# First expert layer of a mixture-of-experts stage in three float32r products instead of one float32 product

## The chip, the core and the metric

The kernel runs on one core of a Trainium2 chip. The metric is the device time of one execution in microseconds, the median of several runs. TensorE (PE in the profile) multiplies, ScalarE (ACT), VectorE (DVE) and GpSimd (POOL) work elementwise, and SyncE (SP) issues most of the transfers. PEld is TensorE's weight load, which is shown on a row of its own.

## The reference

The input is x of 8 x 512 tokens with 256 features. Three blocks follow each other, each with a residual sum and a layer norm behind it:

```
x = layernorm(x + attention(x))                 # 16 heads, with its own inner residual and norm
x = layernorm(x + cross_attention(x, ctx, phi)) # one head of 256, three score biases from phi
x = layernorm(x + experts(x))
```

The experts: router logits are x @ router_w.T over 8 experts; each token takes the two best, weighted by a softmax over the two logits. One expert is

```
h1 = gelu(x @ w1[e].T + b1[e])     # 256 -> 1024
y  = h1 @ w2[e].T + b2[e]          # 1024 -> 256
```

All data is float32.

## The kernel before, in words

The kernel is one program with a queue of instructions written out by hand for each engine; the engines wait for each other by counting semaphores, and the order in each queue is the order of the code.

**First stage.** The 4096 tokens are 32 units (UNITS) of 128. One loop iteration works on seven units at once, each at another step (LEADS, line 379): `front` projects q, k and v, `peak` finds the maxima of scores, `row` moves them, `soft` does scores and exponentials, `attn` finishes attention, `cross` is cross-attention, and `route` the router. `soft` is unit n, `attn` n-1, `cross` n-2, `route` n-3. An iteration has 16 steps k, and every engine has its work for step k in functions `side(k, ...)`. The last three iterations, `soft.off` = UNITS, UNITS+1 and UNITS+2, are the drain: only `attn`, `cross` and `route` still have a unit. Each routed token row is written twice to `sorted_x` in DRAM, at its place in the region of each of its two experts, by indirect DMAs of POOL (line 634).

**Splitting w2.** The second expert layer already runs in three float32r products. Its weights are loaded once (8 MB), and 16 half experts are split during the last iterations: ACT writes the rounded `w2_high` (line 1007, places in `HIGHS`), DVE writes the rest `w2_low` = w2 - w2_high (line 1210, places in `LOWS`).

**Between the stages.** DVE counts tokens per expert and makes a table of 71 tiles (TILES) of 128 rows, each of one expert (lines 1222 to 1257; the last of them raises `s_tab`). Meanwhile POOL writes eight blocks of padding rows behind the experts' regions by indirect DMA, each after the landing of the one before (line 645), and it comes to its tile loop only when all eight have landed.

**Second stage.** 71 tiles, in a loop (`run_tiles`, line 421). In the iteration of tile t:

- SP fetches the rows of tile t+3 and the 1 MB of w1 for tile t+2 (lines 529, 537). `w1f` has two buffers.
- PE transposes the two halves of the rows of t+1 (line 857), runs the first layer of t (line 868), and the second layer of t-1 (lines 884 to 886). The first layer holds a 128 x 128 block of w1 as weights and streams the 128 rows of the tile past it: 8 blocks of hidden features times 2 blocks of input features, 16 products in float32. The second layer holds 128 x 128 of the hidden values as weights and streams 256 columns of w2: 8 blocks times three products (high x high, high x rest, rest x high), 24 in float32r.
- ACT does eight gelus of 128 x 128 (line 1026) and two rounding copies of 128 x 512 to `hidden_high` (line 1032). `hidden` has two buffers.
- DVE copies the transposed rows of t+1 out of PSUM (line 1268, `prepare`), makes `hidden_low` in two halves (line 1276), and weighs and adds the bias of t-1's result (lines 1285, 1290).
- POOL adds the result of t-1 to `sums` in DRAM by an indirect DMA (line 659), each after the landing of the one before.

**End.** Rows of `sums` are read back, normalised and stored.

## Time and profile before

| what | value |
|---|---|
| median of 3 runs | 1415.43 us (1414.59 to 1419.85) |
| the profiled execution | 1422.76 us |
| its span, first to last instruction | 1420.9 us |
| PE busy | 1262.7 us, 89% of the span |
| PEld busy | 898.9 us, 63% |
| DVE busy | 854.8 us, 60% |
| ACT busy | 788.3 us, 55% |
| POOL busy | 391.3 us, 28% |

The page of the profile shows the span in 40 slices of 35.5 us. In the row of PE the first slices up to about 850 us read 9, then come slices of 8, 7 and 4 (the drain and the table), and from about 900 us to the end of the second stage they read 9 again. PE's busy time is modelled with overlapping matmuls, so 89% does not say that PE works at its peak. How much time one matmul takes in a dense run is read from the distance of two starts.

### The profile page before, as it was taken

How to read it: one execution, taken by the hardware profiler on the slowest of the kernel's cores; microseconds unless marked ns; L12 is line 12 of the kernel's file. 1: busy time of each engine (PE TensorE's matmuls, PEld its weight loads, DVE VectorE, ACT ScalarE, POOL GpSimd, SP SyncE). 2: the span in 40 equal slices, each digit the busy share in tenths (PEclk: the TensorE clock that was granted, in tenths of full speed). 3: DMA queues.
4: the chain of work that ended last, by engine and by line, in shares of the span. 5: the costliest groups of instructions: out<-in, count | busy, mean ns of one | idle time of the engine just before them, and what ended most of it. 6: DMA issues, size and time to landing. Idle time of an engine off the chain costs nothing. (4 is left out here: it accounts for less than half of the span.)

```text
span 1420.9 us, 31647 instructions
## 1 busy us (share of the span) xinstructions
PE 1262.7 (89%) x9430; PEld 898.9 (63%) x9431; DVE 854.8 (60%) x2348; ACT 788.3 (55%) x1625; POOL 391.3 (28%) x560
## 2 busy tenths in 40 slices
PE   3689999999999999999999874779999999999990
PEld 1334555555555555555555432779999999999990
DVE  2567887878787878787878465324334334334334
ACT  0056666666666676666666761435555555555444
POOL 3012233333323232323232323222222222222223
PEclk8699999999999999999999885789999999999995
DMA  5233423232332323232321311656666666666646
GB/s 145 83 113 135 130 71 102 82 96 85 92 92 90 94 80 105 70 114 70 109 68 58 134 42 56 203 154 187 206 199 186 207 198 188 207 196 187 208 126 244
DMA packets 102383, 185.13 MB, mean 130 GB/s; under 512 B 30768, under 2 KB 69936, under 8 KB 92048
## 3 DMA queue, kind: packets, MB, share of 16 engines
q1 hardware_dynamic: 88512, 164.85, 35.8%
q0 software_dynamic: 13776, 19.09, 6.4%
q8 instruction: 50, 0.82, 0.2%
q14 instruction: 45, 0.37, 0.1%
HBM read 125.68 MB, written 31.93 MB: 111 GB/s over the span
## 5 line engine op out<-in xcount | busy, mean ns | idle before, releaser
L997 ACT ACTIVATE b_arena<-p_pe 128x1024 f32<-128x1024 f32 x256 | 262.0, 1023 | 203.8 <-PE p_pe L820 199.9
L1215 DVE TENSOR_REDUCE b_nmx<-p_pm 128x2 f32<-128x1024 f32 x256 | 311.8, 1218 | 74.1 <-PE p_pm L815 72.6
L815 PE MATMUL p_pm<-b_halves 32*128 32x512 f32 x1024 | 193.4, 453 | 32.0 <-DVE b_nmx L1215 19.8
L659 POOL DMA_INDIRECT sums<-b_vx,b_kept x71 | 110.1, 1551 | 351.8 <-DVE b_vx L1290 247.3
L820 PE MATMUL p_pe<-b_halves 32*128 32x512 f32 x1024 | 190.5, 448 | 4.0 <-ACT b_arena L997 4.0
L884 PE MATMUL p_pv<-b_w_high,b_hidden_high 128*128 x568 | 165.3, 291 | 0.0
L815 PEld LDWEIGHTS p_pm<-b_halves 32*128 32x128 f32 x1024 | 79.7, 188 | 130.4 <-DVE b_nmx L1215 79.6
L886 PE MATMUL p_pv<-b_w_high,b_hidden_low 128*128 x568 | 161.1, 284 | 0.0
L885 PE MATMUL p_pv<-b_w_low,b_hidden_high 128*128 x568 | 160.1, 282 | 0.0
L1290 DVE SCALAR_TENSOR_TENSOR b_vx<-p_pv,b_kept,b_bw 128x256 f32<-128x256 f32 x71 | 34.3, 484 | 194.9 <-DMA sums<-b_vx,b_kept 194.8
L1026 ACT ACTIVATE b_vx<-p_pe,b_b 128x128 f32<-128x128 f32 x280 | 79.8, 368 | 115.6 <-PE p_pe L868 115.5
L1026 ACT ACTIVATE b_xin<-p_pm,b_b 128x128 f32<-128x128 f32 x288 | 82.1, 368 | 107.6 <-PE p_pm L868 107.6
L868 PE MATMUL p_pe<-b_x2t,b_arenaf 128*128 128x128 f32 x1120 | 132.7, 277 | 8.9 <-DVE b_x2t L1268 8.9
L868 PE MATMUL p_pm<-b_x1t,b_arenaf 128*128 128x128 f32 x1152 | 136.9, 278 | 0.2 <-DVE b_x1t L1268 0.2
L589 POOL TENSOR_TENSOR b_rs<-b_ve,b_half 128x1 f32<-128x1 f32 x96 | 60.0, 625 | 277.3 <-DVE b_ve L1063 277.3
L868 PEld LDWEIGHTS p_pe<-b_x2t,b_arenaf 128*128 128x128 f32 x1120 | 129.6, 194 | 9.2 <-DVE b_x2t L1268 9.2
L868 PEld LDWEIGHTS p_pm<-b_x1t,b_arenaf 128*128 128x128 f32 x1152 | 133.7, 195 | 0.6 <-DVE b_x1t L1268 0.6
L840 PE MATMUL p_pv<-b_arena 128*17 128x512 f32 x1024 | 128.8, 597 | 0.0
L884 PEld LDWEIGHTS p_pv<-b_w_high,b_hidden_high 128*128 128x128 f32 x568 | 108.3, 191 | 0.0
L885 PEld LDWEIGHTS p_pv<-b_w_low,b_hidden_high 128*128 128x128 f32 x568 | 107.2, 189 | 0.0
L886 PEld LDWEIGHTS p_pv<-b_w_high,b_hidden_low 128*128 128x128 f32 x568 | 106.6, 188 | 0.0
L820 PEld LDWEIGHTS p_pe<-b_halves 32*128 32x128 f32 x1024 | 77.6, 185 | 12.8 <-ACT b_arena L997 8.2
(164 smaller groups left out, 2137.6 us busy)
## 6 DMA issues: line engine op xcount, KB each, us to landing
b_arenaf<-in_w SPq DMA_DIRECT2D x71, 1024.0 KB, 5.0
b_halves<-b_arena SPq DMA_DIRECT2D x128, 128.0 KB
b_xg<-sorted_x SPq DMA_DIRECT2D x71, 129.0 KB, 4.0
b_halves<-b_arena SPq DMA_DIRECT2D x32, 256.0 KB
b_phi<-in_phi SPq DMA_DIRECT2D x32, 256.0 KB, 2.9
b_arena<-in_w SPq DMA_DIRECT2D x8, 1024.0 KB, 5.2
values<-b_xg SPq DMA_DIRECT2D x32, 136.0 KB, 1.7
b_arena<-values SPq DMA_DIRECT2D x128, 34.0 KB, 2.1
```

The source lines that it names most:

```text
L589: pool.tensor_tensor(rs[:, which:which + 1], ve[:, which:which + 1], half[:], ALU.pow).then_inc(done, 1)
L659: pool.indirect_dma_start(sums, bass.IndirectOffsetOnAxis(ap=kept[:, t.r, 1:2].bitcast(U32), axis=0), yo[:, t.r % 2, :], None, bounds_chec ...
L815: done = nc.tensor.matmul(pm[:, i, :], q[peak.r][r, j * P:j * P + P], k[peak.r][r, :], start=first, stop=last)
L820: done = nc.tensor.matmul(pe_[:, i, :], k[soft.r][r, j * P:j * P + P], q[soft.r][r, :], start=first, stop=last)
L840: nc.tensor.matmul(osum[OW * h:OW * h + VW, :], vs[:, u.r, h, jj * VW:jj * VW + VW], prob[:, (jj * HEADS + h) * S:(jj * HEADS + h + 1) * S ...
L868: last = nc.tensor.matmul(hbank[:, c // 4, (c % 4) * P:(c % 4) * P + P], w1f[:, t.r % 2, e * FF + c * P:e * FF + c * P + P], xT[:, e, :], ...
L884: nc.tensor.matmul(pv[:, o.r % 2, 0:E], h, high, start=c == 0, stop=False)
L885: nc.tensor.matmul(pv[:, o.r % 2, 0:E], h, rest, start=False, stop=False)
L886: last = nc.tensor.matmul(pv[:, o.r % 2, 0:E], low, high, start=False, stop=c == FC - 1)
L997: act.activation(prob[:, c0:c0 + 2 * S], pe_[:, :, :].rearrange("p a s -> p (a s)"), ACT.Exp, scale=0.25).then_inc(s_exp, 1)
L1026: last = act.activation(hidden[t.r % 2][:, c * P:c * P + P], (pm, pe_)[t.r % 2][:, c // 4, (c % 4) * P:(c % 4) * P + P], ACT.Gelu, bias=b1 ...
L1215: dve.tensor_reduce(nmx[:, peak.r % 2, c0:c0 + NJ + 1:NJ], pm[:, :, :], AX.X, ALU.max, negate=True).then_inc(s_red, 1)
```

## The change

- The first layer runs in three float32r products too: 8 x 2 x 3 = 48 instead of 16. The weights are still the 128 x 128 blocks of w1, and the 128 rows of the tile are streamed.
- w1 is split in every tile: ACT writes `w1_high` (128 x 1024 twice a tile, one buffer), DVE overwrites w1 in place with the rest `w1f_low` (128 x 1024 twice a tile). The fetch of w1 becomes two transfers of 512 KB.
- The transposed rows are split: ACT writes `xg_high` from PSUM, DVE `xg_low`. DVE's plain copy goes.
- `hidden` has one buffer; its rounding copy moves from ACT to POOL, ahead of the indirect DMA of the tile.
- The places of the w2 split (`HIGHS`, `LOWS`) change, and dummy float32 products (`turn_over`, places in `WARM`) are put into PE's queue in the drain: 26, 29 and 20 in its three iterations, 20 behind it and 18 behind the wait for the table.
- The load of b2 moves into the drain's second iteration; the result buffer `yo` moves to `cx` and `y2`.

```diff
-                if not t.among_first(2):
-                    sp.wait_ge(s_fh, at(2 * t.n - 2))
-                sp.dma_start(w1f[:, t.r % 2, :].rearrange("p (k f) -> p k f", k=ET),
-                             a["w1"][bass.ds(expert, 1)].rearrange("o p k f -> p (o k) f")).then_inc(s_fw[t.r], 16)
+                for c in range(2):
+                    bank = slice(c * FF // 2, (c + 1) * FF // 2)
+                    if not t.among_first(2):
+                        sp.wait_ge(s_fh, at(2 * t.n - 3 + c))
+                    sp.dma_start(w1f[:, t.r % 2, :, bank],
+                                 a["w1"][bass.ds(expert, 1)].rearrange("o p k f -> p (o k) f")[:, :, bank]).then_inc(s_fw[c][t.r], 16)
...
             def scatter(t):
 
+                if t.real():
+                    for c in range(2):
+                        bank = slice(c * FC * P // 2, (c + 1) * FC * P // 2)
+                        pool.wait_ge(s_fg, at(2 * t.n + 1 + c))
+                        if not t.among_first(2):
+                            pool.wait_ge(s_fy, at(t.n - 1))
+                        pool.nop(nofuse=True)
+                        pool.tensor_copy(hidden_high[t.r % 2][:, bank], hidden[:, bank]).then_inc(s_fe, 1)
                 t = t.plus(-1)
...
+            def turn_over(times):
+
+                for _ in range(times):
+                    nc.tensor.matmul(pm[:, 0, 0:P], identf[:], identf[:], start=True, stop=True)
...
             run(iteration)
 
+            turn_over(20)
             pe.wait_ge(s_w2l, len(SPLITS))
             pe.wait_ge(s_tab, 1)
+            turn_over(18)
...
                     for c in range(FC):
-                        if c % 4 == 0 and not t.among_first(2):
-                            pe.wait_ge(s_fg, at(2 * t.n - 3 + c // 4))
+                        if c % 4 == 0:
+                            pe.wait_ge(s_w1l, at(2 * t.n + 1 + c // 4))
+                            if not t.among_first(2):
+                                pe.wait_ge(s_fg, at(2 * t.n - 3 + c // 4))
+                        bank = hbank[:, c // 4, (c % 4) * P:(c % 4) * P + P]
                         for e in range(ET):
-                            last = nc.tensor.matmul(hbank[:, c // 4, (c % 4) * P:(c % 4) * P + P],
-                                                    w1f[:, t.r % 2, e * FF + c * P:e * FF + c * P + P], xT[:, e, :],
-                                                    start=e == 0, stop=e == ET - 1)
+                            high = w1_high[:, e, c * P:c * P + P]
+                            nc.tensor.matmul(bank, high, xh[:, e, :], start=e == 0, stop=False)
+                            nc.tensor.matmul(bank, high, xl[:, e, :], start=False, stop=False)
+                            last = nc.tensor.matmul(bank, w1f_low[:, t.r % 2, e, c * P:c * P + P], xh[:, e, :], start=False, stop=e == ET - 1)
...
+                for half in range(2):
+                    if t.real():
+                        act.wait_ge(s_fh, at(2 * t.n + 1 + half))
+                        if not t.first():
+                            act.wait_ge(s_fl, at(2 * t.n - 1 + half))
+                        for c in range(4 * half, 4 * half + 4):
+                            last = act.activation(hidden[:, c * P:c * P + P], (pm, pe_)[t.r % 2][:, half, (c % 4) * P:(c % 4) * P + P],
+                                                  ACT.Gelu, bias=b1[:, bass.ds(expert * FC + c, 1)])
                         last.then_inc(s_fg, 1)
...
+                    if n.real():
+                        bank = slice(half * FF // 2, (half + 1) * FF // 2)
+                        act.wait_ge(s_fw[half][n.r], at(16 * n.b + 16))
+                        if not n.first():
+                            act.wait_ge(s_fh, at(2 * n.n - 1 + half))
+                        act.activation(w1_high[:, :, bank], w1f[:, n.r % 2, :, bank], ACT.Copy).then_inc(s_w1h, 1)
...
+                for c in range(2):
+                    if n.real():
+                        bank = slice(c * FF // 2, (c + 1) * FF // 2)
+                        dve.wait_ge(s_w1h, at(2 * n.n + 1 + c))
+                        dve.tensor_tensor(w1f_low[:, n.r % 2, :, bank], w1f[:, n.r % 2, :, bank],
+                                          w1_high[:, :, bank].bitcast(F32), ALU.subtract).then_inc(s_w1l, 1)
+                    if t.real():
+                        bank = slice(c * FC * P // 2, (c + 1) * FC * P // 2)
+                        dve.wait_ge(s_fe, at(2 * t.n + 1 + c))
+                        dve.tensor_tensor(hidden_low[t.r % 2][c][:], hidden[:, bank],
+                                          hidden_high[t.r % 2][:, bank].bitcast(F32), ALU.subtract).then_inc(s_fl, 1)
...
+        LOWS = [(UNITS - 2, 6)] * 2 + [(UNITS - 1, 6)] * 4 + [(UNITS, 6)] * 5 + [(UNITS + 1, 6)] * 4 + [(UNITS + 2, 6)]
+        WARM = [{2: 6, 3: 3, 6: 3, 7: 3, 10: 4, 11: 3, 14: 3}, {2: 10, 3: 4, 4: 2, 6: 3, 10: 5, 11: 2, 14: 3}, {3: 12, 8: 2, 11: 6}]
```

## Rows read from the trace of the kernel before

**Rows 1.** Windows: stretch, its length, busy us (instructions) per engine, granted clock, DMA share, GB/s.
```profile
860.00:870.00 10.00, 7.17 (x18) 4.34 (x18) 2.08 (x6) 3.00 (x8) 2.90 (x3) 0.50 0.11 40
...
1000.00:1200.00 200.00, 200.00 (x1746) 200.00 (x1745) 78.67 (x213) 105.70 (x303) 46.52 (x31) 1.00 0.65 197
```

**Rows 2.** Timeline of PE, one tile of the second stage: start, duration, engine, line, operands.
```profile
1102.33 0.38 PE L857 MATMUL p_pz<-b_identf,b_xg 128*128 128x128 f32 x2
1102.55 3.74 PE L868 MATMUL p_pe<-b_x2t,b_arenaf 128*128 128x128 f32 x32
1106.04 0.37 PE L884 MATMUL p_pv<-b_w_high,b_hidden_high 128*128 x1
1106.24 0.28 PE L885 MATMUL p_pv<-b_w_low,b_hidden_high 128*128 x1
...
1108.97 0.38 PE L857 MATMUL p_pz<-b_identf,b_xg 128*128 128x128 f32 x2
```

**Rows 3.** Groups of weight loads by shape, whole span: busy, mean ns, idle before.
```profile
L868 PEld LDWEIGHTS p_pm<-b_x1t,b_arenaf 128*128 128x128 f32 x1152 | 133.7, 195 | 0.6 <-DVE b_x1t L1268 0.6
L884 PEld LDWEIGHTS p_pv<-b_w_high,b_hidden_high 128*128 128x128 f32 x568 | 108.3, 191 | 0.0
L766 PEld LDWEIGHTS p_pv<-b_chosen,b_onesb 128*128 128x128 bf16 x32 | 3.2, 100 | 0.4
```

**Rows 4.** Timeline of PEld in the first stage: float32r loads after idle, and the router's.
```profile
509.64 0.18 PEld L815 LDWEIGHTS p_pm<-b_halves 32*128 32x128 f32 x1 [0.22 <-issue]
...
509.75 0.18 PEld L815 LDWEIGHTS p_pm<-b_halves 32*128 32x128 f32 x1
...
510.45 0.52 PEld L792 LDWEIGHTS p_pv<-b_rw,b_x2t 128*128 128x128 f32 x4 [0.51 <-issue]
```

**Rows 5.** Groups by shape on ACT, DVE and POOL: busy, mean ns, idle before.
```profile
L1026 ACT ACTIVATE b_xin<-p_pm,b_b 128x128 f32<-128x128 f32 x288 | 82.1, 368 | 107.6 <-PE p_pm L868 107.6
L1007 ACT ACTIVATE b_w_high<-b_arena 128x1024 fp32r<-128x1024 f32 x16 | 16.2, 1046 | 0.0
...
L1210 DVE TENSOR_TENSOR b_w_low<-b_arena,b_w_high 128x1024 fp32r<-128x1024 f32 x16 | 19.3, 1218 | 1.5 <-ACT b_w_high L1007 1.5
...
L616 POOL TENSOR_TENSOR b_arena<-b_arena 128x512 fp32r<-128x512 f32 x32 | 41.5, 1296 | 135.1 <-ACT b_arena L942 135.0
```

**Rows 6.** Timeline from the table to the first tiles, and the last product.
```profile
890.32 0.18 DVE L1257 TENSOR_SCALAR b_table<-b_tabf 1x71 int32<-1x71 f32 x1
...
899.07 6.08 PE L868 MATMUL p_pm<-b_x1t,b_arenaf 128*128 128x128 f32 x32 [0.19 <-DVE b_x1t L1268]
...
940.95 4.32 PE L868 MATMUL p_pe<-b_x2t,b_arenaf 128*128 128x128 f32 x20 [8.94 <-DVE b_x2t L1268]
...
1384.04 0.28 PE L884 MATMUL p_pv<-b_w_high,b_hidden_high 128*128 x1
```

**Rows 7.** Timeline of POOL: first two and last of eight padding blocks, first result.
```profile
887.91 0.97 POOL L645 DMA_INDIRECT sorted_x<-b_pad,b_padto  x1 [0.30 <-issue]
891.36 0.97 POOL L645 DMA_INDIRECT sorted_x<-b_pad,b_padto  x1 [2.47 <-DMA sorted_x<-b_pad,b_padto]
...
929.19 0.97 POOL L645 DMA_INDIRECT sorted_x<-b_pad,b_padto  x1 [5.16 <-DMA sorted_x<-b_pad,b_padto]
935.99 1.57 POOL L659 DMA_INDIRECT sums<-b_vx,b_kept  x1 [5.83 <-DMA sorted_x<-b_pad,b_padto]
```

**Rows 8.** Timelines in the drain and the first stage: PE's cross scores, DVE's attention sum.
```profile
507.40 1.88 PE L742 MATMUL p_pz<-b_kx,b_qxt 128*128 128x512 f32 x4
...
846.60 2.35 DVE L1210 TENSOR_TENSOR b_w_low<-b_arena,b_w_high 128x1024 fp32r<-128x1024 f32 x2
848.87 0.41 DVE L1121 TENSOR_TENSOR b_y<-p_pz,b_xb 128x256 f32<-128x256 f32 x1
...
865.01 3.75 PE L742 MATMUL p_pz<-b_kx,b_qxt 128*128 128x512 f32 x4 [0.81 <-ACT b_qxt L953]
```

More of the change, by code:

```diff
@@ L233, in build_decoder @@
         kept = sb("kept", [P, 4, 2], F32)
-        w1f = arenaf[:, :].rearrange("p (a f) -> p a f", a=2)
-        xgt = x1t, x2t
-        hidden = [xin[:, :, :].rearrange("p u e -> p (u e)"), vx[:, FC * P:2 * FC * P]]
+        w1f = arenaf[:, :].rearrange("p (a k f) -> p a k f", a=2, k=ET)
+        w1f_low = rounded("w1_low", 2 * ET * FF, "arenaf")[:, :].rearrange("p (a k f) -> p a k f", a=2, k=ET)
+        w1_high = rounded("w1_high", ET * FF, "vx")[:, :].rearrange("p (k f) -> p k f", k=ET)
+        xg_high, xg_low = ([rounded(f"xg_{part}{g}", E, under)[:, :].rearrange("p (e t) -> p e t", e=ET) for g, under in enumerate(names)]
+                           for part, names in (("high", ("x1t", "x2t")), ("low", ("cxt", "qxt"))))
+        hidden = xin[:, :, :].rearrange("p u e -> p (u e)")
         hidden_high = [rounded(f"hidden_high{g}", FC * P, "kx", g * FC * P) for g in range(2)]
@@ L239, in build_decoder @@
         bw = sb("bw", [P, E], F32)
-        yo = vx[:, 0:2 * E].rearrange("p (a e) -> p a e", a=2)
+        yo = cx, y2
         tot = arena1[:, 0:GROUPS * LAST * E].rearrange("p (a e) -> p a e", e=E)
@@ L998, in iteration @@
                     side(k, st_)
-                    part = split(HIGHS, soft, k)
-                    if part:
-                        i, e, c, words = part
+                    for i, e, words in split(HIGHS, soft, k):
                         act.wait_ge(s_w2[e], 16)
@@ L1014, in tile @@
             def tile(t):
[L1016 to L1032 removed]
+                n = t.plus(1)
@@ L1205, in iteration @@
                     prompt(k, st_)
-                    part = split(LOWS, soft, k)
-                    if part:
-                        i, e, c, words = part
+                    for i, e, words in split(LOWS, soft, k):
                         dve.wait_ge(s_w2h, i + 1)
```

88 lines of the change are left out of this document (37 added, 51 removed).

## The prediction

> **What bounds the kernel now.** I read the page's 40 slices first: PE reads 9 from about 900 us on, while DVE reads 3 and 4 and ACT 4 and 5. The windows confirm it: in 200 us of the second stage PE and its weight load are busy for all 200.00 us, DVE for 78.67, ACT for 105.70, POOL for 46.52, at granted clock 1.00, the 2.4 GHz level [rows 1]. So the second stage, 71 tiles, is bound by PE, and a change of PE's work per tile counts in full while the others stay below one tile's period.
>
> The timeline of PE gives the tile [rows 2]: transposes at 1102.33, first layer at 1102.55, second layer at 1106.04, next transposes at 1108.97. That is 0.22 + 3.49 + 2.93 = 6.64 us, and 71 x 6.64 = 471.4 us. The first layer is 32 records (two for each of 16 float32 products), 3.49 / 32 = 109 ns apart. In the second layer 23 steps of float32r products lie between 1106.24 and 1108.97: 119 ns each.
>
> **The steady state: what sets the distance of two products.** The new first layer has 48 float32r products of 128 columns. The hope is that 128 columns take half of what the second layer's 256 take, 60 ns. But each product has its own weight load of 128 x 128, even where the same block is used twice in a row: the second layer's first line has 568 loads for 568 products, and its second line, with the same weights, loads them again (one load to each product in the window, 1745 to 1746) [rows 1, 3]. How long does a float32r weight load keep the loader busy?
>
> - Its mean is 191 ns, like float32's 195 and unlike bfloat16's 100 [rows 3].
> - That is not time spent behind a running product: at 509.64, after 0.22 us of idleness, a float32r load took 0.18, and the next one for the same quarter of the array began 0.11 us later [rows 4].
> - The router streams only 8 columns, so its products are nearly nothing; its four loads still took 0.52 us in all. With 0.19 for one, (0.52 - 0.19) / 3 = 110 ns from one to the next [rows 3, 4].
>
> So a load of 128 columns occupies the loader for 107 to 110 ns, float32r or not. Where the products last as long as the loads (both layers now), this is hidden: loads run beside products. With 128 columns in one pass the product is shorter than its load, and the load sets the distance. The lower end is 107 ns. The upper end within this theory is the 119 ns of the float32r pairs, if the 10 ns above float32's 109 belong to the load and not to the 256 columns. No row tells these apart; I take the middle, 113 ns. First layer after: 48 x 0.113 = 5.42 us instead of 3.49, that is +1.93 us per tile (1.65 to 2.22), and 71 x 1.93 = **+137 us** (117 to 158). The period becomes 8.57 us.
>
> The Trainium skill, "TensorE: Matmul & The Clock Gate", section "Weight-path perf modes", says that fast weight load is on for 128 weights of any type but FP32. If float32r counts as such a type, its loads would be short and the hope would come true. The bfloat16 row (100 ns) agrees with the rule; the float32r row (191 ns) speaks against it for this type. I go by the row; what the rule would give is the first rival.
>
> **Do the others stay below 8.57 us?** Per tile [rows 5]:
> - ACT: eight gelus of 0.29 net (four ran in 1.14), 2.3 us, two splits of w1 of 1.05, a PSUM copy of about 0.38: 4.8 us. It loses two copies of 0.63.
> - DVE: two w1 subtractions of 1.22, two hidden ones of 0.69, and about 1.5 of small ones: 5.3 us.
> - POOL: no row has its copy of 128 x 512. Below is the 0.54 us of its memset of that size, above the two-input 1.30 of line 616; I take 1.0, nearer to the operation of the same operands. Twice that and the indirect DMA of 1.57 [rows 7]: 3.6 us, 4.2 at the upper end.
>
> The chain through the single `w1_high` also fits. Half h of the first layer ends; ACT does four gelus (1.17), splits w1 (1.05), DVE subtracts (1.22): 3.5 us later half h of the next tile's weights is ready, while PE comes back to that half only after the other half, the second layer and the transposes, 2.7 + 2.9 + 0.2 = 5.8 us. The hidden chain (gelu, POOL, DVE: 1.2 + 1.0 + 0.7 = 2.9 us) has a whole first layer more. Both waits added are therefore covered by PE, with 2.3 us to spare. Queued behind POOL's copies is only the indirect DMA, which has 8.57 - 3.6 us free. Transfers move the same bytes over more time. All this costs nothing.
>
> **The start of the second stage.** Before: the table is ready at 890.5, the first layer starts at 899.07, 8.6 us later, takes 6.08 instead of 3.74 us as the clock is still low, and then PE stands still for 8.94 us before 940.95 [rows 6], because a result could not be scattered: POOL was still writing padding blocks, the last issued at 929.19, and free at 935.99 [rows 7]. With the low clock behind that pause (about 2 us), the last product starts at 1384.04 and ends near 1384.3 [rows 6]: 890.5 + 471.4 + 22.4.
>
> After: POOL's rounding copies of tile 0 stand behind the same eight padding blocks in its queue. DVE waits for them in its iteration of tile 0, between the two halves of tile 1's weights. So PE can do the first layer of tile 0 and half of tile 1's, and then stands until POOL is free. The first layer starts 10.3 us behind the table (ACT splits x, 0.4, and w1, 1.05, DVE subtracts, 1.22, less DVE's copy of before). Half of tile 1's weights costs a wait of about 1.9 us, as the gelu table load (1.3) and four gelus stand ahead of the split. PE stops some 20.5 us behind the table. When is POOL free? Unladen a padding block took 3.45 us (887.91 to 891.36), laden the others 5 to 7 [rows 7]. While PE stands, no w1 is fetched, so I take four laden and four unladen: 36 us instead of 48, until some 34 us behind the table; copy, subtraction and w1 subtraction bring PE's start to 37. Loss: 10.3 + 1.9 + 16.5 + 2 (low clock again) = 30.7 instead of 22.4 us: **+8 us** (0 if all blocks go unladen, +18 if none does).
>
> **The drain.** Its matmuls run at granted clock 0.50, the 1.2 GHz level [rows 1]: the cross scores take 3.75 us instead of 1.88 [rows 8]. If the dummies hold the clock up, three such groups give back about 5 us. The w2 subtractions stand ahead of the attention sum in one place (2.35 us at 846.60, the sum at 848.87 [rows 8]) and of two more steps of the same chain, some 4 us; at their new place, step 6, DVE mostly waits for PE's scores anyway. Against this stand the dummies themselves, 218 ns each at the high clock, 75 of them in the iterations, mostly in idle gaps: 2 us. Together **-7 us** (-11 to 0; were the clock not to rise, dummies of 0.43 us would eat the gain). The last 18 dummies (3.9 to 7.7 us) lie in the 7.3 us in which PE waits for the first rows anyway, and warm the clock for tile 0.
>
> **The end.** Scatters used to queue behind a shorter period; with 8.57 us they don't: **-3 us** (-5 to 0).
>
> **Sum.** 137 + 8 - 7 - 3 = +135. On the profiled execution's own 1422.76 us that is 1558; the median of the runs shown stands 7.3 us lower, so I forecast **1551 us**. The two ends of the load's price move this by 20 us, start, drain and end by some 20 more: 1505 to 1595 for this case. Chance 0.83.
>
> **Rivals.**
> - *Short float32r loads (faster).* Place: the first layer of every tile. If the distance were 60 ns, half the second layer's, the first layer would take 2.9 us, PE 6.03 us, and the w1 chain (F+5.8, as above, with halves of 1.45) and DVE's 5.3 us would hold the period near 6.1: 71 x -0.54 = -38 us, with +12 at the start (PE stands longer), -7 and -3: -36, about **1379 us**. It decides once the distance falls below 73 ns, where the forecast's sum is back at 1415 (each ns is 48 x 71 = 3.4 us, and 136 / 3.4 = 40). For it: the second layer's 119 ns could be 107 of columns and 12 of something short. Against it: the 0.11 us from load to load in rows 4. Chance 0.10. (The Trainium skill's page above, section "Back-to-back issue gap", states 81 ns for sustained pairs at 128 columns; by that the first layer would be 3.89 us, and the time about 1442 us, still slower than before.)
> - *Four passes for short streams.* If float32r with 128 columns went at plain float32's pace, 2 x 109 = 218 ns, the first layer would be 10.5 us: 71 x 5.04 = +358 on the forecast, about **1909 us**. For it: no row has float32r with under 256 columns. Against it: none shows such a step. Chance 0.04.
> - *Load and product one after the other.* 107 + 54 = 161 ns: +2.3 us x 71 = +164, **1715 us**. Against it: the second layer would then need 214 ns a product and takes 119. Chance 0.03.
>
> **How the numbers follow.** The predicted time is the likeliest case's. 1500 to 1600 holds 0.83 of which a few hundredths are lost at its ends, so close to 8 in 10; stretching it to the rivals would only add empty space. Faster by over 0.5% (7 us, about what a measurement can tell from no change): the first rival with a distance below 71 ns, 0.08. Within 0.5%: the same rival at 71 to 75 ns, 0.02. Slower, all else: 0.90.
>
> **What would show it.** Right: first-layer products 107 to 119 ns apart in PE's timeline, weight loads busy all through with 48 of about 190 ns; a period near 8.6 us; ACT and DVE idle for 3 us a tile; PE idle some 16 us once, near 905 to 920 us, with DVE's `hidden_low` waiting for POOL behind the padding blocks; clock 1.00 in the drain, and the table some 7 us earlier. Wrong: a distance near 60 ns with shorter loads (first rival), or near 218 ns; or a PE that waits in every tile for `w1_low` or `hidden_low`, which would mean that one of the two chains is longer than its rows say.

## The result and the profile after

The changed kernel takes 1545.17 us (median of 4 runs, 1540.25 to 1549.64), the kernel before 1415.01 us beside it (1414.51 to 1419.85): a ratio of 1.0904 with an interval of 1.0864 to 1.0944, **130 us slower**. The forecast was 1551 us. The profiled execution took 1549.64 us with a span of 1547.8, against 1422.76 and 1420.9 before; the two spans differ by 126.9 us, and that is what the traces have to account for.

The page of the kernel after, engines first, then the groups that are new (group: line, engine, operation, operands, count | busy us, mean ns | idle before, releaser):

```profile
PE 1417.0 (92%) x10790; PEld 1056.5 (68%) x10791; DVE 1010.1 (65%) x2490; ACT 862.4 (56%) x1696; POOL 478.1 (31%) x702
...
L1312 DVE TENSOR_TENSOR b_w_low<-b_arenaf,b_w_high 128x1024 fp32r<-128x1024 f32 x142 | 174.5, 1230 | 261.9 <-ACT b_w_high L1065 261.9
...
L1065 ACT ACTIVATE b_w_high<-b_arenaf 128x1024 fp32r<-128x1024 f32 x142 | 152.3, 1073 | 0.0
...
L667 POOL CAST b_hidden_high<-b_xin 128x512 fp32r<-128x512 f32 x142 | 88.9, 626 | 169.4 <-ACT b_xin L1057 167.3
...
L897 PEld LDWEIGHTS p_pe<-b_xg_high,b_w_high 128*128 128x128 f32 x560 | 109.9, 196 | 11.6 <-DVE b_w_low L1312 11.6
```

The float32r weight load of the first layer takes 196 ns, as float32's did (195, [rows 3]). ScalarE's split (1073) and VectorE's (1230) cost what the same shapes cost for w2 [rows 5]; POOL's rounding copy is cheaper than I took it, 626 ns.

Windows of the kernel after (stretch, length, busy us and instructions per engine, granted clock, DMA share, GB/s), beside [rows 1]:

```profile
1000.00:1200.00 200.00, 200.00 (x1755) 200.00 (x1754) 113.21 (x211) 109.10 (x264) 66.16 (x72) 1.00 0.57 157
```

PE is busy for the whole of it at the full clock, DVE and ACT little over half of it. The second stage is still bound by PE, as in [rows 1]. Its timeline over one tile, beside [rows 2] (start, duration, engine, line, operands):

```profile
1199.27 0.31 PE L897 MATMUL p_pm<-b_xg_high,b_w_high 128*128 128x128 f32 x1
...
1199.75 0.27 PE L898 MATMUL p_pm<-b_xg_low,b_w_high 128*128 128x128 f32 x1
...
1204.55 0.28 PE L899 MATMUL p_pm<-b_xg_high,b_w_low 128*128 128x128 f32 x1
1204.66 0.34 PE L913 MATMUL p_pv<-b_w_high,b_hidden_high 128*128 x1
...
1207.59 0.38 PE L883 MATMUL p_pz<-b_identf,b_xg 128*128 128x128 f32 x2
```

From 1199.75 to 1204.55 lie 43 steps: 111.6 ns from product to product. First layer 5.39 us, second layer 2.93 as before, transposes 0.13 of their own (the next tile's first product starts at 1207.72). The transposes, one pair a tile, give the period. Those of 33 tiles earlier begin at 929.01:

```profile
929.01 0.38 PE L883 MATMUL p_pz<-b_identf,b_xg 128*128 128x128 f32 x2
```

(1207.59 - 929.01) / 33 = 8.442 us. The single tile of [rows 2] gave 6.64 us before; the transposes of 62 tiles of that kernel, 955.95 to 1368.46, give 6.653. The steady state thus cost 71 x (8.442 - 6.653) = 127.0 us.

The start of the second stage, beside [rows 6, 7]: timelines of DVE, PE and POOL from the table on (in square brackets the idle time before and what ended it).

```profile
881.51 0.18 DVE L1288 TENSOR_SCALAR b_table<-b_tabf 1x71 int32<-1x71 f32 x1
```

```profile
889.19 0.44 PE L883 MATMUL p_pz<-b_identf,b_xg 128*128 128x128 f32 x2 [3.09 <-DMA b_xg<-sorted_x]
...
892.48 0.45 PE L897 MATMUL p_pm<-b_xg_high,b_w_high 128*128 128x128 f32 x1 [1.58 <-DVE b_w_low L1312]
...
894.22 0.42 PE L899 MATMUL p_pm<-b_xg_high,b_w_low 128*128 128x128 f32 x1
...
919.84 0.48 PE L897 MATMUL p_pe<-b_xg_high,b_w_high 128*128 128x128 f32 x1 [11.42 <-DVE b_w_low L1312]
```

```profile
914.11 0.97 POOL L652 DMA_INDIRECT sorted_x<-b_pad,b_padto  x1 [4.43 <-DMA sorted_x<-b_pad,b_padto]
916.94 1.16 POOL L667 CAST b_hidden_high<-b_xin 128x512 fp32r<-128x512 f32 x2 [1.86 <-DMA sorted_x<-b_pad,b_padto]
```

The table is ready at 881.7, the first layer starts 10.8 us later, and its first products lie (894.22 - 892.48) / 8 = 0.2175, and from there on 0.213 us apart: the clock is at the 1.2 GHz level. POOL is held by its padding blocks until 916.9, VectorE's `hidden_low` waits 14.99 us for it, and the weights of tile 1's second half wait behind that on VectorE: PE stands for 11.42 us. The pause is as forecast in kind, with other sizes. The clock comes back late (windows, columns as above):

```profile
903.00:919.00 16.00, 5.42 (x26) 5.23 (x24) 1.42 (x2) 2.52 (x7) 4.07 (x5) 0.50 0.33 99
...
927.00:929.00 2.00, 2.00 (x17) 2.00 (x16) 1.53 (x2) 0.44 (x1) 0.24 (x1) 0.89 0.77 267
```

The last product ends near 1514.3, which is 881.7 + 71 x 8.442 + 33.2. Before, from the table (890.5) to the last product's end (1384.55), it was 21.7 us over 71 x 6.653: the start costs 11.5 us more. From there to the end of the span pass 33.5 us (before 36.4).

**The balance of the two spans.** Steady state +127.0; start +11.5; drain -12.0 (from the end of the last attention sums of the first stage to the table 46.4 us instead of 58.4); end -2.8; and +3.1 that the first stage itself took in this one execution, in code that the change doesn't touch (it is there at the first attention sums already, which begin at 84.74 instead of 81.59). Sum +126.8, measured +126.9.

That last term matters below. In the profiled executions of the kernels of this study the last attention sums end anywhere between 828.5 and 835.3 us; it is 835.26 in the kernel after and 831.57 in experiment 4, whose edit lies wholly behind that point. Two times that differ by a few us can differ by that alone. Parts of this size are therefore read from the traces, from the last attention sums or the table on.

### The profile page after: what moved, and what is told of

Read it like the earlier page. It is cut to its first block, busy times and chain, and to the rows that moved or that the text cites. A ratio compares the mean times of both kernels' runs of the same rounds, so it can differ in the third digit from the quotient of the medians.

```text
span 1547.8 us, 35677 instructions
## 1 busy us (share of the span) xinstructions
PE 1417.0 (92%) x10790; PEld 1056.5 (68%) x10791; DVE 1010.1 (65%) x2490; ACT 862.4 (56%) x1696; POOL 478.1 (31%) x702
## 4 chain that ended last, share of the span: by engine, by line
PE 82%; DVE 8%; DMA 3%; issue 3%; ACT 2%; POOL 1%; SPq 0%; DVEq 0%; ACTq 0%; POOLq 0%
PE p_pm L839 10%; PE p_pv L864 7%; PE p_pz L712 5%; PE p_pv L913 5%; PE p_pv L914 4%; PE p_pv L915 4%; PE p_pm L899 4%; PE p_pe L899 4%; PE p_pm L898 4%; PE p_pe L898 4%; PE p_pe L897 4%; PE p_pm L897 4%; PE p_pz L766 4%; PE p_pz L802 4%; DVE b_nmx L1246 3%
## 5 line engine op out<-in xcount | busy, mean ns | idle before, releaser
L1312 DVE TENSOR_TENSOR b_w_low<-b_arenaf,b_w_high 128x1024 fp32r<-128x1024 f32 x142 | 174.5, 1230 | 261.9 <-ACT b_w_high L1065 261.9
L897 PE MATMUL p_pe<-b_xg_high,b_w_high 128*128 128x128 f32 x560 | 157.6, 281 | 11.4 <-DVE b_w_low L1312 11.4
L897 PE MATMUL p_pm<-b_xg_high,b_w_high 128*128 128x128 f32 x576 | 161.7, 281 | 1.6 <-DVE b_w_low L1312 1.6
L899 PE MATMUL p_pm<-b_xg_high,b_w_low 128*128 128x128 f32 x576 | 161.3, 280 | 0.0
L898 PE MATMUL p_pm<-b_xg_low,b_w_high 128*128 128x128 f32 x576 | 160.6, 279 | 0.0
L899 PE MATMUL p_pe<-b_xg_high,b_w_low 128*128 128x128 f32 x560 | 156.6, 280 | 0.0
L898 PE MATMUL p_pe<-b_xg_low,b_w_high 128*128 128x128 f32 x560 | 155.9, 278 | 0.0
L1065 ACT ACTIVATE b_w_high<-b_arenaf 128x1024 fp32r<-128x1024 f32 x142 | 152.3, 1073 | 0.0
L667 POOL CAST b_hidden_high<-b_xin 128x512 fp32r<-128x512 f32 x142 | 88.9, 626 | 169.4 <-ACT b_xin L1057 167.3
L897 PEld LDWEIGHTS p_pe<-b_xg_high,b_w_high 128*128 128x128 f32 x560 | 109.9, 196 | 11.6 <-DVE b_w_low L1312 11.6
```

Of the source, the lines that this page charges most:

```text
L897: nc.tensor.matmul(bank, high, xh[:, e, :], start=e == 0, stop=False)
L898: nc.tensor.matmul(bank, high, xl[:, e, :], start=False, stop=False)
L899: last = nc.tensor.matmul(bank, w1f_low[:, t.r % 2, e, c * P:c * P + P], xh[:, e, :], start=False, stop=e == ET - 1)
L1312: dve.tensor_tensor(w1f_low[:, n.r % 2, :, bank], w1f[:, n.r % 2, :, bank], w1_high[:, :, bank].bitcast(F32), ALU.subtract).then_inc(s_w1l, 1)
```

## Experiments

The theory to be tested: a float32r product of 128 columns can't come more often than its weight load allows, 107 to 119 ns; three of them cost more than the two that one float32 product makes. The rivals: the columns set the distance, or the chains through `w1_high` and `hidden_low` do. Apart from that, the drain and the start were to be priced alone.

**1. Half the columns.** Everything else of the kernel after as it is; 64 columns per product in the first layer, 128 in the second.

```diff
-nc.tensor.matmul(bank, high, xh[:, e, :], start=e == 0, stop=False)
+nc.tensor.matmul(bank[:, 0:64], high, xh[:, e, 0:64], start=e == 0, stop=False)   # and the two others
-nc.tensor.matmul(pv[:, o.r % 2, 0:E], ...
+nc.tensor.matmul(pv[:, o.r % 2, 0:P], ...
```

> Leaves out half the rows of the first layer's stream (64 columns instead of 128) and half the columns of the second layer's (128 instead of 256); the same weight loads. Theory (the load of 128 columns of weights sets the distance of two products): the first layer stays at 111 ns a product though its stream is halved, and the second falls from 121 to about 111. Period 8.41 to about 8.2 us, time about 15 us below the changed kernel's 1545. Rival (the stream sets it, 128 columns being slow in float32r): the first layer falls to about 60 ns, the period to about 6 us or what the other engines allow, the time below 1400. Open: the second layer's extra 10 ns; if it stays at 119 to 121, it belongs to the load or the hand-over, if it falls to 111, to the 256 columns.

Measured: 2044.7 us, a single run (before 1420.71). None of the expected numbers, since a thing changed that was to be held: the clock. Its windows:

```profile
1000.00:1100.00 100.00, 100.00 (x473) 100.00 (x473) 32.68 (x60) 27.71 (x67) 18.26 (x19) 0.50 0.30 80
```

PE is busy without a gap and yet stands at the 1.2 GHz level through the second stage. Its products are 213 ns apart in either layer:

```profile
1001.35 0.40 PE L897 MATMUL p_pe<-b_xg_high,b_w_high 128*128 128x64 f32 x1
1001.57 0.40 PE L898 MATMUL p_pe<-b_xg_low,b_w_high 128*128 128x64 f32 x1
```

The reading is still good for the question: 64 columns at the low clock need 213 ns, and so do the 128 columns of tile 0 in the kernel after (894.22 above). Half the columns, the same distance: the columns don't set it.

**2. The same columns with fewer loads.** `xh` and `xl` lie side by side, so that one load of `w1_high` serves 256 columns: 32 loads per tile, not 48. The sums that go to the neighbouring half of the bank are not added up, so part of the layer's sum is left out.

```diff
-nc.tensor.matmul(bank, high, xh[:, e, :], start=e == 0, stop=False)
-nc.tensor.matmul(bank, high, xl[:, e, :], start=False, stop=False)
+nc.tensor.matmul(wide, high, xg_pair[t.r % 2][:, e, :, :].rearrange("p h t -> p (h t)"), start=e == 0, stop=False)
```

> The rounded rows and their rest lie side by side and are streamed past w1_high in one product of 256 columns, so 32 products and loads instead of 48, with as many columns in all (the two halves are not added up, so part of the sum is left out). Theory (load): a block takes 111 + 121 = 232 ns, the first layer 3.7 us instead of 5.35, the period 6.75 us, the time 1545 - 118 = about 1427. Rival (columns set the time): nothing changes, 1545. If one of the chains through w1_high or the hidden values is longer than its rows say, PE waits in every tile and the period stays above 6.75.

Measured: 1430.8 us (a single run). PE works almost without a gap:

```profile
1000.00:1100.00 100.00, 100.00 (x857) 99.81 (x856) 77.31 (x130) 65.25 (x161) 46.95 (x45) 1.00 0.69 196
```

857 records at 58 a tile (32 + 24 + 2) are 14.8 tiles in 100 us, 6.77 us each (6.83 over the whole stage). All 384 columns per weight block still pass; a third of the loads is gone, and with it 1.62 of the 1.79 us that the change had added. **Loads with their products, not columns, are what the change pays for.**

A load and its product went together here, and no experiment changes the load alone. Two readings of the trace before part them. Two loads for the same quarter of the array begin 0.11 us apart [rows 4] while the first product still runs; and it isn't the issuing of instructions that takes this time, since eight float32r loads for four quarters begin between 509.64 and 509.76, the last of them here:

```profile
509.76 0.18 PEld L820 LDWEIGHTS p_pe<-b_halves 32*128 32x128 f32 x1
```

**3. Only the first of three passes.** Left out: both products with a low part; everything else, the splits among it, is done.

```diff
-nc.tensor.matmul(bank, high, xh[:, e, :], start=e == 0, stop=False)
-nc.tensor.matmul(bank, high, xl[:, e, :], start=False, stop=False)
-last = nc.tensor.matmul(bank, w1f_low[...], xh[:, e, :], start=False, stop=e == ET - 1)
+last = nc.tensor.matmul(bank, high, xh[:, e, :], start=e == 0, stop=e == ET - 1)
```

> Only the product high x high of the first layer is left (16 instead of 48); the splits of w1, of the rows and of the hidden values all stay. PE then needs 1.8 + 2.9 + 0.2 = 4.9 us a tile, so the period shows what the other engines and the chains allow. From my rows: DVE 5.3 us busy, the w1 chain about 6: a period near 6.1 us, the time 1545 - 2.3 x 71 = about 1382. If instead the chains were short, 5.3 to 5.4 us (DVE alone) and about 1330; if longer than their rows say, 7 us or more and above 1445.

Measured: 1433.07 us (a single run), 50 us over what I expected. PE has 16 records less per tile than before and the kernel is no faster. Windows and groups of this kernel:

```profile
1000.00:1200.00 200.00, 169.78 (x1224) 163.79 (x1223) 147.83 (x262) 131.35 (x320) 94.78 (x90) 0.90 0.69 193
```

```profile
L1315 DVE TENSOR_TENSOR b_hidden_low<-b_xin,b_hidden_high 128x512 fp32r<-128x512 f32 x142 | 124.1, 874 | 130.5 <-POOL b_hidden_high L667 130.5
L667 POOL CAST b_hidden_high<-b_xin 128x512 fp32r<-128x512 f32 x142 | 123.5, 1144 | 7.0 <-ACT b_xin L1055 5.2 <-DMA sorted_x<-b_pad,b_padto 1.8
...
L897 PE MATMUL p_pe<-b_xg_high,b_w_high 128*128 128x128 f32 x560 | 79.2, 286 | 53.7 <-DVE b_w_low L1310 53.7
```

1224 records at 42 a tile in 200 us make 6.86 us. PE waits for `w1_low` 53.7 us in one of the two groups, VectorE for POOL's rounding copy. The timeline shows the loop:

```profile
1101.74 1.56 POOL L674 DMA_INDIRECT sums<-b_cx,b_kept  x1 [3.58 <-DVE b_cx L1322]
1102.74 1.74 POOL L667 CAST b_hidden_high<-b_xin 128x512 fp32r<-128x512 f32 x2
1103.96 1.08 DVE L1315 TENSOR_TENSOR b_hidden_low<-b_xin,b_hidden_high 128x512 fp32r<-128x512 f32 x1 [0.96 <-POOL b_hidden_high L667]
1104.96 1.21 DVE L1310 TENSOR_TENSOR b_w_low<-b_arenaf,b_w_high 128x1024 fp32r<-128x1024 f32 x1
1106.09 0.68 DVE L1315 TENSOR_TENSOR b_hidden_low<-b_xin,b_hidden_high 128x512 fp32r<-128x512 f32 x1
1106.23 1.11 PE L897 MATMUL p_pe<-b_xg_high,b_w_high 128*128 128x128 f32 x8 [1.02 <-DVE b_w_low L1310]
1106.70 0.48 DVE L1322 SCALAR_TENSOR_TENSOR b_y<-p_pv,b_kept,b_bw 128x256 f32<-128x256 f32 x1
...
1108.08 2.38 POOL L674 DMA_INDIRECT sums<-b_y,b_kept  x1 [3.60 <-DVE b_y L1322]
```

VectorE's result (1100.38) lets POOL issue the scatter; the rounding copies stand behind it; `hidden_low` waits for them; `w1_low` and the next result stand behind `hidden_low` on VectorE. One turn is 6.34 us here (1101.74 to 1108.08), the one before it 7.15 (from 1094.59), 6.86 in the mean. I had compared each chain with PE's time and left out that both run through the same two queues in turn. The kernel after would have met a floor of this kind, had float32r loads been short; 6.9 us for it is an estimate, as PE's own work is 4.9 us a tile here and would have been 6.0. It lies above the 6.65 us of before.

**4. The padding blocks without their waits, in the kernel after.** The last six are issued one behind the other; the first tiles wait for fewer of them.

```diff
-pool.wait_ge(s_padd, 16 * (e + 2))
+if e < 2:
+    pool.wait_ge(s_padd, 16 * (e + 2))
...
-sp.wait_ge(s_padd, expert * 16 + 48)
+sp.wait_ge(s_padd, more + 48)      # more: 0 for the first expert, else 112, from the table
```

> The changed kernel with POOL's last six padding blocks issued without waiting for each other; SP's fetch of a tile of expert 0 waits for the first block, of any other for all eight. Theory (PE's 11.4 us pause and part of the slow start come from POOL's rounding copies behind the padding blocks): POOL is free some 12 to 16 us behind the first block instead of 38, the pause goes, and the time falls by 11 to 15 us to about 1532. Rival (the pause is made by the w1 chain or by code loading): POOL is free early, the pause stays, less than 3 us.

Measured: 1538.41 us (1534.8 to 1539.62; ratio to before 1.0833, 1.0791 to 1.0874). POOL's last block starts at 887.17 instead of 914.11, and PE has no pause any more. Yet less than the 11.42 us of the pause comes of it: about 10 by the ratios (1.0904 to 1.0833 of 1420), and 9.1 in the traces from the table to the last product (623.5 us instead of 632.6). 1.9 us are lost ahead of the first product, which starts 12.7 us behind the table and not 10.8. And the low clock stays (windows):

```profile
892.00:903.00 11.00, 11.00 (x54) 11.00 (x54) 2.59 (x6) 4.44 (x11) 0.61 (x1) 0.50 0.32 109
...
916.00:918.00 2.00, 2.00 (x19) 2.00 (x18) 1.28 (x5) 0.39 (x1) 0.00 (x0) 0.94 0.24 65
```

PE is busy for 24 us, from 892 to 916, without a gap and its clock stays at 0.50; it rises in the second layer of tile 0, behind the first layers of tiles 0 and 1. In the kernel before, the float32 first layer of tile 0 took 6.08 us instead of twice 3.74 [rows 6], so the clock rose inside it.

**5. The drain's part alone, on the kernel before.** New places of the w2 splits, the dummies, the move of b2's load; the float32 first layer stays.

```diff
+SPLITS, HIGHS, LOWS, WARM, turn_over(...) and the load of b2 of the change; nothing else
```

> The kernel before with only the drain's part of the change: the new places of the w2 split, the dummies, the earlier load of b2. The first layer stays one float32 product, and ScalarE, VectorE and GpSimd keep their work in the second stage. Theory (the table came 8.8 us earlier in the changed kernel because of this part alone, and everything behind the table shifts with it): about 1415 - 9 = 1406 us. Rival (the gain of the drain is eaten in the second stage, as GpSimd's padding blocks still end late): the table is ready at 882, but the pause before the sixth tile grows, and the time is within 3 us of before.

Measured: 1403.18 us (1402.69 to 1403.4; ratio 0.9892, 0.9862 to 0.9922). The last sums to the table: 45.6 us instead of 58.4. And the first layer of tile 0 runs warm: it starts at 882.11 and takes 3.84 us, not 6.08. The pause is there still (8.42 us). So part of the change is worth 15 us, and it is faster than the kernel before by itself.

```profile
860.00:870.00 10.00, 8.00 (x70) 7.54 (x69) 6.53 (x46) 1.68 (x4) 4.96 (x6) 1.00 0.12 40
```

Against [rows 1], the same stretch at clock 1.00 instead of 0.50.

**6. The same without the dummies.**

```diff
 def turn_over(times):
-    for _ in range(times):
-        nc.tensor.matmul(pm[:, 0, 0:P], identf[:], identf[:], start=True, stop=True)
+    return
```

> The kernel before with the drain's part of the change but without the dummy products. Theory (of the 12 us between the last sums of the first stage and the table, about half comes from the clock that the dummies hold up, half from the w2 subtractions' new places): the table is 52 us behind the last sums (58.4 before, 46 with both), the time about 1410. Rival: the places alone give all of it (46 us, 1406), or nothing (58 us, 1417).

Measured: 1408.2 us (1407.11 to 1416.9; ratio 0.9934, 0.9905 to 0.9962). Last sums to the table 50.2 us: the places alone are worth 8.2 us of the drain, the dummies 4.6 more, and in tile 0 another 1.7 (its first layer takes 5.58 us here, 3.84 with them). This is one trace of each kernel.

**7. The padding blocks alone, on the kernel before.** The edit of experiment 4.

> The kernel before with only the padding blocks changed: the last six are issued without waiting for each other, and the fetch of a tile waits for the first block (expert 0) or for all eight. Theory (the 8.94 us pause before 940.95 comes from GpSimd being late behind its padding blocks): pause and the low clock behind it go, 11 us: about 1404 us. Rival (the pause only moves, since the blocks then collide with the fetches of w1 and of the first rows): less than 4 us.

Measured: 1410.74 us (1406.61 to 1414.08; ratio 0.9949, 0.9928 to 0.9971), 7 us instead of 11 in the medians. In the trace, the fastest of the eight runs, it is 10.0 us from the table to the last product (484.0 instead of 494.0), near what was expected. The pause is gone, but the blocks now all move at the time at which tile 0's rows and weights are fetched, and PE waits for the rows for 15.80 us (before 14.35, both counted from the first stage's last product).

**8. Both on the kernel before.** The edits of 4 and 5.

> Both of the above in one kernel. If the two parts are independent: 9 + 11 = 20 us, about 1395 us, faster than both kernels of the study. If they overlap (the earlier table only lengthened the pause), 11 us, about 1404.

Measured: 1401.08 us (1400.34 to 1404.81; ratio 0.9884, 0.985 to 0.9917). By the medians the blocks hardly give anything beside the drain's part, but the traces say otherwise. From the table to the last product this kernel takes 484.0 us, as in experiment 7, where experiment 5 takes 493.2; from the last attention sums to the end it takes 565.0 against 572.4. The first stage ends 6.0 us later in this execution (834.48 against 828.52), in code that is the same in both, and that hides the gain. Whether it does so in the other executions too no trace shows. Its first layer starts 10.7 us behind the table, as the transfers move 348 GB/s shortly before (885 to 890). It is the lowest time measured, but its interval and that of experiment 5 overlap nearly whole.

**9. The second layer with 128 columns, on the kernel before.** Half of its result columns are left out.

```diff
-nc.tensor.matmul(pv[:, o.r % 2, 0:E], ...
+nc.tensor.matmul(pv[:, o.r % 2, 0:P], ...
```

> The kernel before with half the columns of the second layer left out (128 of 256 streamed); its first layer is the float32 one. Theory (the load of 128 columns sets the distance, and the extra of the second layer belongs to the 256 columns it streams): its distance falls from 119 to 111 ns, the period from 6.64 to 6.45 us, the time by 14 us, if the clock stays at 1.00. If the extra belongs to float32r loads, 119 stays. If the stream sets the distance: 60 ns, period about 5.2, time about 1315.

Measured: 1412.37 us in a single run, 5 us under before where 14 were expected. The trace has the 14: from the table to the last product 480.0 us instead of 494.0. The distance is what it was for (the timeline of its second layer):

```profile
1199.77 0.28 PE L884 MATMUL p_pv<-b_w_high,b_hidden_high 128*128 x1
1199.88 0.28 PE L885 MATMUL p_pv<-b_w_low,b_hidden_high 128*128 x1
...
1201.67 0.28 PE L886 MATMUL p_pv<-b_w_high,b_hidden_low 128*128 x1
```

17 steps in 1.90 us: 111.8 ns, where 256 columns need 119. The 7 to 8 ns belong to the columns, and the float32r load's own pace is the same in either layer (111.6 and 111.8 ns).

**10. 96 columns in the first layer of the kernel after.** The last 32 columns of each product are left out.

```diff
-nc.tensor.matmul(bank, high, xh[:, e, :], ...)
+nc.tensor.matmul(bank[:, 0:96], high, xh[:, e, 0:96], ...)      # and the two others
```

> The changed kernel with 96 of 128 columns streamed in the first layer (a quarter of the rows left out), the second layer whole. Theory (the weight load sets the distance): at the 2.4 GHz level the distance stays 111 ns and the time 1545. Rival (the stream counts): the distance falls to about 85 to 90 ns, the time by some 70 us. What the clock does with a quarter less to stream is open: if it falls to the 1.2 GHz level, as in the run with 64 and 128 columns, the distance is 213 ns and the time near 2040.

Measured: 1643.67 us in a single run. A quarter of the columns less, and 100 us more. Windows, and the timeline across one rise of the clock:

```profile
1000.00:1200.00 200.00, 200.00 (x1476) 200.00 (x1475) 98.51 (x180) 90.22 (x219) 55.15 (x59) 0.82 0.47 130
```

```profile
1200.78 0.41 PE L898 MATMUL p_pe<-b_xg_low,b_w_high 128*128 128x96 f32 x1
1200.99 0.41 PE L899 MATMUL p_pe<-b_xg_high,b_w_low 128*128 128x96 f32 x1
...
1207.82 0.27 PE L899 MATMUL p_pm<-b_xg_high,b_w_low 128*128 128x96 f32 x1
...
1208.93 0.27 PE L897 MATMUL p_pm<-b_xg_high,b_w_high 128*128 128x96 f32 x1
```

213 ns a step at 1200.8, and 111 ns from 1207.1 on (1207.82 to 1208.93 in ten steps): the same two distances as with 128 columns; between them lie only a few steps where the clock changes. What the 96 columns change is how long the clock stands at either level, 0.82 in the mean. With the clock held up this kernel would, by the 111 ns, have taken as long as the kernel after (not run); what I had left open in the expectation (whether the clock holds) went the other way, for part of the time.

**11. Rounding back on ScalarE, in the kernel after.**

```diff
-pool.tensor_copy(hidden_high[t.r % 2][:, bank], hidden[:, bank]).then_inc(s_fe, 1)
+act.activation(hidden_high[t.r % 2][:, words], hidden[:, words], ACT.Copy).then_inc(s_fe, 1)
```

> The changed kernel with one part undone: the rounding of the hidden values is on ScalarE again (0.63 us twice a tile) and not behind GpSimd's padding blocks. Theory (the 11.4 us pause after the first tile comes from that place alone, and ScalarE has the time, 4.9 + 1.3 of 8.41 us): no pause, a period still 8.41, about 1545 - 10 = 1535 us. Rival (ScalarE's longer chain to w1_high delays the next tile's weights): the pause goes, but PE waits in every tile and the time is above 1545.

Measured: 1535.12 us (1532.7 to 1539.52; ratio 1.0823, 1.0788 to 1.0858), as expected.

```profile
1000.00:1200.00 200.00, 200.00 (x1755) 200.00 (x1755) 111.96 (x210) 137.32 (x312) 36.91 (x24) 1.00 0.57 156
```

ACT is busier by 28 us of 200 and PE as full as before: the steady state doesn't care. What is won lies at the start, where VectorE no longer waits for POOL behind the padding blocks: PE has no pause, and still the clock stays at 0.50 from 892 to 910 us. From the table to the last product it takes 622.6 us, 10.0 less than the kernel after. So moving the rounding to POOL was a loss of about 10 us in itself, the same pause that went in experiment 4.

**12. Four result buffers, on the kernel of experiment 5.** So PE can run on while POOL writes padding blocks.

```diff
-if not o.among_first(2):
-    dve.wait_ge(s_fs, at(16 * o.n - 16))
+if not o.among_first(4):
+    dve.wait_ge(s_fs, at(16 * o.n - 48))
+dve.tensor_copy(places[:, o.r, :], kept[:, o.r, 1:2].bitcast(I32))
```

> The kernel before with the drain's part of the change and four result buffers instead of two (with an own copy of the row numbers), so VectorE need not wait for GpSimd's late scatters. Theory (the 8.4 us pause at the sixth tile and the low clock behind it come from the two buffers and the padding blocks): pause gone, 9 to 11 us less than with the drain's part alone (1403): about 1393. Rival (GpSimd stays behind and the pause only comes two tiles later, smaller): 1400.

Measured: 1408.55 us (1404.57 to 1410.64; ratio 0.9912, 0.9884 to 0.994), not 10 us faster than experiment 5, as I had expected; the two ratios' intervals overlap. The pause did go: from its first product to its last, PE takes 473.8 us instead of 485.2. But from the last product to the end pass 45.4 us instead of 33.5. The two cancel. The 5 us by which its median stands above experiment 5's are not explained by this: in the traces the difference is 7.9 us, of which 6.6 arose before the last attention sums (835.13 against 828.52), where the edit changes nothing. POOL's timeline of the two kernels, first this one, then experiment 5:

```profile
1355.98 1.54 POOL L659 DMA_INDIRECT sums<-b_vx,b_places  x1 [3.04 <-DVE b_vx L1298]
...
1378.49 1.54 POOL L659 DMA_INDIRECT sums<-b_vx,b_places  x1 [2.92 <-issue]
```

```profile
1366.14 1.54 POOL L658 DMA_INDIRECT sums<-b_vx,b_kept  x1 [4.54 <-DVE b_vx L1296]
1370.63 1.54 POOL L658 DMA_INDIRECT sums<-b_vx,b_kept  x1 [2.95 <-DMA sums<-b_vx,b_kept]
```

Under the weights' transfers a scatter comes every 6.6 us, which is also PE's period: POOL never catches up with what it owes from the padding blocks. PE ends at 1363.4 and POOL has its last scatter issued at 1378.49, the last ones 4.5 us apart as the transfers have ended. The pause was not waste but the time in which POOL's queue came level; taken away there, it is given back at the end. Experiments 7 and 8 show the other way: there POOL has written its padding blocks early, owes nothing, the pause goes, and the end stays at 34 us.

## Why the prediction came out as it did

The likeliest case was the right one: a float32r load of 128 columns sets the distance, slower by 9%, 1551 forecast and 1545 measured. Its steps one by one:

- **Distance of two products.** Forecast 113 ns out of 107 to 119, measured 111.6. The 10 ns of the float32r pairs above float32's 109 were mostly the 256 columns' (experiment 9), so the value near the lower rows would have been the better choice. 48 x 1.4 ns = 0.07 us, and the transposes cost a little less than their 0.22: the period is 8.44 us, not 8.57, and the term of +137 us was over-sized by 10: it is +127.0.
- **That the load sets it, not the columns.** That columns don't set it is shown by experiments 1, 9 and 10 (64, 96 and 128 columns, one distance at either clock) and from the other side by 2 (a third of the loads and products gone, 1.62 of 1.79 us gone). That it is the load rests on the rows of loads named in experiment 2; no run changed the load alone. The Trainium skill, "TensorE: Matmul & The Clock Gate", "Weight-path perf modes", has the fast weight load on for 128 weights of every type but FP32; if float32r were such a type for the chip, the loads of the row above would not be 196 ns, float32's own figure. By the rule the trace would have to show something near bfloat16's 100 [rows 3]. The 81 ns a product at 128 columns of the Trainium skill, "TensorE: Matmul & The Clock Gate", "Back-to-back issue gap", isn't reached either: 111.6.
- **ACT, DVE and POOL stay below the period.** Right for the kernel after; POOL's copy was taken at 1.0 us and is 0.63. In experiment 3, where it stands beside VectorE's work, it takes 1.14 in the mean.
- **The start, forecast +8, measured +11.5.** Three of its four terms were off. The first layer at T + 10.3 (T is the table): 10.8. The wait of 1.9 for half of tile 1's weights: none, PE has no gap between 892.48 and 908.42. The pause, 16.5: 11.4, since PE came to it later. The low clock, 2: about 12. Tile 0's first layer and half of tile 1's, 72 products and transposes, took 15.9 us (892.48 to 908.42) where 72 x 0.1116 = 8.0 stand at the full clock, and behind the pause some 7.7 us more went at half speed (+3.8). I had the last 18 dummies "warm the clock for tile 0". They ended at 886.1, PE then stood 3.09 us for tile 0's rows and shorter times twice more, and the clock of tile 0's first layer was low. In the kernel of experiment 5 the dummies did what I said: there the same dummies are followed by rows after 1.12 us, and by float32 products. The kernel of experiment 12 lies between the two: its dummies take the same 4.26 us, PE stands 2.65 us behind them, and float32 products follow.

```profile
888.55 0.68 PE L868 MATMUL p_pz<-b_identf,b_xg 128*128 128x128 f32 x4 [2.65 <-DMA b_xg<-sorted_x]
889.61 5.47 PE L879 MATMUL p_pm<-b_x1t,b_arenaf 128*128 128x128 f32 x32 [0.37 <-DVE b_x1t L1275]
```

The clock falls near 890 us in both. Here it is back inside the first layer of tile 0 (5.47 us, where the layer took 3.84 at the full clock and twice 3.74 would be the low one), while float32r products of 128 columns left it low for 15.9 us without any gap in the kernel after, and for over 20 in experiments 4 and 11. So how long the clock stayed low went with the products that followed. That it fell may come from the gap, as 1.12 us in experiment 5 left it up; but in experiment 8 it fell for a short while behind gaps of 1.10 and 1.39 us, so the length of the gap is not shown to decide it. The parts of the start add up to 10.8 + 7.9 + 11.4 + 3.8 = 33.9 of the measured 33.2.
- **The drain, forecast -7, measured -12.** Mechanisms as named, sizes under-estimated: the places 8.2 instead of 4, the clock net of the dummies' own time 4.6 in experiment 6 (5 less 2 forecast). The clock in the drain was 1.00 or near it.
- **The end, -3:** measured -2.8, as the scatters follow a longer period.
- **The first rival** (short loads, 1379 us) fell with the distance. But its working had a fault of its own, which experiment 3 found: "would hold the period near 6.1". The two chains pass through the same queues of VectorE and POOL one behind the other, with the scatter between, and closed at 6.9 us there. With free loads the change would have been slower too, about 1433 us if experiment 3 stands for it, so that part of my 0.10 for this case belonged to the slower side. Four passes (1909 us) and load and product one after the other (1715 us) fell by the distance alone.

The 6 us that the forecast stood too high are what is left of errors of both signs: -10 in the steady state and -5 in the drain against +3 at the start, and +3 in the first stage of this execution. That makes 8 to 9 us on the profiled execution; the profiled executions stand 4.5 us (after) and 7.7 us (before) above their medians, which gives back 3. That the total came within 0.4% is in part luck: the mechanism was right, several sizes were not.

## What to carry to other kernels

Before float32 products are split into float32r passes, count weight loads, not columns: at 128 columns a load cost 111.6 ns whatever streamed behind it, so two passes of float32 (218 ns) beat three of float32r (335 ns), and the three need a load that serves more columns: with 256 they take 3 x 119 = 357 ns, and a float32 product 432, as its two records come 216 ns apart there (line 778 of the kernel before, 421.87 to 423.16 in six steps). A change of several parts is best priced part by part: here the drain's part alone made the kernel 1% faster, and was buried under the first layer's 9%. And a pause behind a late queue is only won if the queue's lateness goes: with more buffers alone (experiment 12) its period was PE's own and the debt was paid at the end, with the queue's early work done sooner (experiments 7 and 8) 9 to 10 us were won.

## What the runs showed of the hardware that I had not expected

- A PE that is busy without a gap may still stand at the 1.2 GHz level. The granted clock was 0.50 through the second stage with 64 columns in the first layer and 128 in the second, 0.82 with 96 and 256, 1.00 with 128 and 256; and with 128 and 256 it stayed at 0.50 through the first layers of tiles 0 and 1 (892 to 910 us in experiments 4 and 11) and rose only when the second layer ran. What is at stake is seen in experiment 1: half the columns, 500 us more (a single run).
- A float32r load's pace follows the clock: 111.6 ns at the high level, 213 at the low one.
- VectorE is slower beside POOL: `hidden_low` takes 0.68 us by itself, and 1.08 in 70 of the 71 cases of experiment 3 in which it overlaps POOL's copy. The copy takes 0.61 by itself, 0.63 in the mean in the kernel after and 1.14 in experiment 3. There 45 of its 142 copies took 1.2 us beside POOL's own indirect DMA with VectorE idle, so VectorE isn't the only thing that stretches it.
- When a scatter of 128 rows lands depends on its place between the weights' fetches and not only on their rate. Queued one behind the other in experiment 12, they took 5.9 us to land (median, 950 to 1040 us, 193 GB/s), and one came every 6.6 us; issued right behind their results in experiment 7 they took 3.8 us (same stretch, 194 GB/s), as they do at the end when the fetches have ended (one every 4.5 us).
